# Logits and row maximum in one instruction, projections ahead of the first scores, products by high parts first, and moved expert loads, in a graph-attention and expert layer

### What does this kernel compute?

```python
q, k, v = [(xn @ W).reshape(8, n, 256) for W in (Wq, Wk, Wv)]      # xn = layernorm(x), n = 1354
a = einsum('hnd,hmd->hnm', q, k) * 256 ** -0.5 + adj + adj
a = where(adj == 0, -1e6, a)
a = where(adj == 0, 0, softmax(a, -1))
x = x + (einsum('hnm,hmd->hnd', a, v) -> (n, 8 * 256)) @ Wout
y = layernorm(x)
gate, idx = top_2(y @ Wg + bg)                                      # softmax over the two
x = x + y + sum of gate * (gelu(y @ W1[e] + b1[e]) @ W2[e] + b2[e]) over the two experts e
```

### What was edited?

Logits and maximum become one `tensor_tensor_reduce`, for which the bias and mask are scaled beforehand (on ScalarE, in the first head). The norm is made with a per-row scalar operand. All twelve projection groups of a head come ahead of its first scores, with other PSUM banks and another split of the three output groups. `attend` takes all matmuls with the high parts of the probabilities first, and waits for the low parts after them. Expert pieces are loaded between heads, with one more at the sixth tile. Whole experts are loaded later in the last head, and two stores move to ScalarE's queue.

```diff
-PG = [(0, 4), (4, 4), (8, T - 8)]
+PG = [(0, 4), (4, 3), (7, T - 7)]
-        PAIR = (4, 0, 2) * 2 + (4, 0) + (6, 4) * 3 + (6,)
+        PAIR = (4, 0, 2) * 2 + (4, 0, 6, 2, 4, 6) + (6, 4, 6)
...
# sync queue, turn
-                    sp.wait_ge(s["av_done"], i - 1)
+                    sp.wait_ge(s["av_hi_done"], i - 1)
                 sp.dma_start_transpose(probT[:, i % 2, 0, :]...)
                 sp.wait_ge(s["p_lo"], i + 1)
+                if t >= 2:
+                    sp.wait_ge(s["av_done"], i - 1)
                 sp.dma_start_transpose(probT[:, i % 2, 1, :]...)
...
             for h in range(H - 1):
                 for t in range(T):
-                    i = h * T + t
-                    if i >= 8 and i % 2 == 0 and (i - 8) // 2 < 4 * E:
-                        expert_piece((i - 8) // 2)
                     turn(h, t)
-                    if t == 2:
-                        wout(h + 1)
+                    if t == 5 and h > 0:
+                        expert_piece(piece)
+                        piece += 1
+                wout(h + 1)
+                for _ in range(min(4, 4 * E - piece)):
+                    expert_piece(piece)
+                    piece += 1
...
             h = H - 1
-            for t in range(3):
+            sp.wait_ge(s["proj_done"], GROUPS * h + 12)
+            expert_in(0)
+            for t in range(T):
                 turn(h, t)
-            for e in range(3):
-                expert_in(e)
-            for t in range(3, T):
-                turn(h, t)
-                if t == used + 1:
-                    expert_in(7)
+            expert_in(1)
+            expert_in(2)
             sp.wait_ge(s["qk_done"], T * H)
-            for e in range(3, 5):
-                expert_in(e)
-            experts_in(range(5))
-            sp.wait_ge(s["ynsp_lo"], T)
-            for rows, view in token_rows(yn_rows, ynsp.rearrange("p t s d -> p t (s d)")):
-                sp.dma_start(rows, view).then_inc(s["yn_stored"], 16)
+            expert_in(3)
             sp.wait_ge(s["acc_done"], T * H + 1)
             sp.dma_start(b2bc, b2.partition_broadcast(P)).then_inc(s["b2_loaded"], 16)
-            expert_in(5)
-            sp.wait_ge(s["base_ready"], 1)
-            for rows, view in token_rows(out, acc[:, :, :]):
-                sp.dma_start(rows, view).then_inc(s["base_stored"], 16)
-            sp.wait_ge(s["x_in"], 16 * (XR + 1))
-            expert_in(6)
-            experts_in(range(5, E))
+            for e in range(4, E):
+                expert_in(e)
+            experts_in(range(E))
...
# ScalarE
+            def bias_scaled(t):
+                act.wait_ge(s["masks_made"], t + 1)
+                copy(bias[:, t, :], bias[:, t, :], S_LOGIT / HALF).then_inc(s["masks_scaled"], 1)
             def head(h, first=False, last=False):
-                group(h, 0)
                 if not first:
                     probs(h - 1, T - 1)
-                group(h, 1)
-                if not first:
                     probs_hi(h - 1, T - 1)
-                for k in range(2, 8):
+                for k in range(8):
                     group(h, k)
...
-                group(h, 8)
-                group(h, 9)
+                for k in range(8, 12):
+                    group(h, k)
                 probs(h, 0)
-                group(h, 10)
-                group(h, 11)
-                probs_hi(h, 0)
                 for k in range(12, GROUPS):
                     group(h, k)
+                probs_hi(h, 0)
...
+                if t == T:
+                    act.wait_ge(s["ynsp_lo"], T)
+                    for rows, view in token_rows(yn_rows, ynsp.rearrange("p t s d -> p t (s d)")):
+                        A.dma_start(rows, view).then_inc(s["yn_stored"], 16)
...
+            act.wait_ge(s["base_ready"], 1)
+            for rows, view in token_rows(out, acc[:, :, :]):
+                A.dma_start(rows, view).then_inc(s["base_stored"], 16)
...
# VectorE
-                V.scalar_tensor_tensor(logits, flat[...], HALF / S_LOGIT, bias[:, t, :],
-                                       ALU.mult, ALU.add).then_inc(s["logits_done"], 1)
+                V.tensor_tensor_reduce(logits, flat[...], bias[:, t, :], HALF / S_LOGIT, -3.0e38,
+                                       ALU.add, ALU.max, col(rowmax, t)).then_inc(s["logits_done"], 1)
-                V.tensor_reduce(col(rowmax, t), logits, AX.X, ALU.max).then_inc(s["rowmax_ready"], 1)
-                dve.wait_ge(s["rowmax_ready"], i + 1)
-                V.scalar_tensor_tensor(norm[:], col(rowmax, t), 0.5 * HALF * MASKED, recip[:], ALU.is_gt, ALU.mult)
+                V.tensor_scalar(norm[:], col(rowmax, t), 0.5 * HALF * MASKED, recip[:], ALU.is_gt, ALU.mult)
...
+                for k in range(8, 12):
+                    group(h, k)
                 row_logits(h, 0)
-                group(h, 8)
                 row_shift(h, 0)
-                for k in range(9, 12):
+                for k in range(12, GROUPS):
                     group(h, k)
-                probs_lo(h, 0)
...
-                for k in range(12, GROUPS):
-                    group(h, k)
+                probs_lo(h, 0)
...
# TensorE, attend
                 pe.wait_ge(s["turned_hi"], 16 * (i + 1))
+                for c, k in enumerate(rows):
+                    for b in range(2):
+                        last = M.matmul(out_ps, probT[0:k, i % 2, 0, c * P:(c + 1) * P], vo[0:k, b, c, :], ...)
+                last.then_inc(s["av_hi_done"], 1)
                 pe.wait_ge(s["turned_lo"], 16 * (i + 1))
-                for c in range(T):
-                    last = three(ps[:, O_BANK[t % 2], 0:D], lambda a: probT[0:k, i % 2, a, c * P:(c + 1) * P],
-                                 lambda b: vo[0:k, b, c, :], c == 0, c == T - 1)
+                for c, k in enumerate(rows):
+                    last = M.matmul(out_ps, probT[0:k, i % 2, 1, c * P:(c + 1) * P], vo[0:k, 0, c, :], ...)
                 last.then_inc(s["av_done"], 1)
# TensorE, head
                 project(h, 6, first)
-                project(h, 7, first)
+                for k in range(7, 12):
+                    project(h, k, first)
                 scores(h, 0)
-                for k in range(8, 12):
-                    project(h, k, first)
                 for k in range(12, 15):
                     project_out(h, k)
```

More of the change, by code:

```diff
@@ L234, in build @@
             xn_ready xT_done xT_hi xT_lo b1_done b1_ready w_hi w_lo w_scaled w_lo_pool
-            tail_zero masks_made masks_ready pads_ready prob_pad
+            tail_zero masks_made masks_scaled masks_ready pads_ready prob_pad
             wo_free wo_loaded wo_hi proj_done proj_hi proj_lo
-            qk_done logits_done rowmax_ready shift_ready exp_done p_hi p_lo turned_hi turned_lo av_done recip_ready norm_ready acc_done
+            qk_done logits_done shift_ready exp_done p_hi p_lo turned_hi turned_lo av_hi_done av_done recip_ready norm_ready acc_done
             stage_free piece_loaded0 piece_loaded1 piece_hi piece_scaled piece_stored
@@ L362, in _ @@
             sp.wait_ge(s["prob_pad"], 1)
+            piece = 0
             for h in range(H - 1):
                 for t in range(T):
-                    i = h * T + t
-                    if i >= 8 and i % 2 == 0 and (i - 8) // 2 < 4 * E:
-                        expert_piece((i - 8) // 2)
                     turn(h, t)
-                    if t == 2:
-                        wout(h + 1)
[L371 to L374, removed]
+                    if t == 5 and h > 0:
[5 more added lines that the diff above has]
+                    piece += 1
+            assert piece == 4 * E
             def expert_in(e):
@@ L387, in _ @@
             h = H - 1
-            for t in range(3):
+            sp.wait_ge(s["proj_done"], GROUPS * h + 12)
+            expert_in(0)
+            for t in range(T):
                 turn(h, t)
-            for e in range(3):
-                expert_in(e)
-            used = -(-(we_end - at_bias) // (4 * N))
-            for t in range(3, T):
-                turn(h, t)
-                if t == used + 1:
-                    sp.wait_ge(s["logits_done"], T * h + used)
-                    expert_in(7)
-            sp.wait_ge(s["qk_done"], T * H)
-            for e in range(3, 5):
-                expert_in(e)
-            experts_in(range(5))
-            sp.wait_ge(s["ynsp_lo"], T)
-            for rows, view in token_rows(yn_rows, ynsp.rearrange("p t s d -> p t (s d)")):
-                sp.dma_start(rows, view).then_inc(s["yn_stored"], 16)
+                if t == 2:
+                    sp.wait_ge(s["piece_stored"], 16 * 4 * E)
+                    sp.dma_start(wg_sb, Wg.rearrange("(f p) e -> p f e", p=P)).then_inc(s["gate_in"], 16)
+                    sp.dma_start(bgbc, bg.partition_broadcast(P)).then_inc(s["gate_in"], 16)
+            expert_in(1)
+            expert_in(2)
+            sp.wait_ge(s["qk_done"], T * H)
+            expert_in(3)
```

(68 more changed lines are left out.)

### Where does the old version spend its time?

The page is one execution under the profiler, slowest core; times in us unless marked ns, Lnnn a source line. Parts: engine busy times, 40 slices in busy tenths (PEclk is TensorE's granted clock), DMA queues, the critical chain, the costliest instruction groups (busy, mean ns, idle before and its releaser), DMA issues.

```text
span 1191.8 us, 24599 instructions
## 1 busy us (share of the span) xinstructions
PE 1053.0 (88%) x9736; PEld 829.1 (70%) x9737; DVE 844.6 (71%) x1175; ACT 443.1 (37%) x679; POOL 347.9 (29%) x228
## 2 busy tenths in 40 slices
PE   1898889999999889989998999899897873999996
PEld 1766576668667756776687668666865653899895
DVE  6779965886688568756874787488556678666664
ACT  5342333442344233433343343334332343334332
POOL 1233340344044224420440245123000002354442
PEclk9899999999999999999999999999999885999998
DMA  7735441675277337824880687166317885533222
GB/s 282 277 52 94 91 115 43 154 172 122 38 175 173 70 84 171 169 66 86 183 169 19 148 175 150 36 138 132 62 25 258 182 206 188 159 51 48 48 45 23
DMA packets 287319, 145.34 MB, mean 122 GB/s; under 512 B 256426, under 2 KB 276114, under 8 KB 286076
## 3 DMA queue, kind: packets, MB, share of 16 engines
q1 hardware_dynamic: 277052, 119.64, 44.8%
q0 software_dynamic: 10176, 24.39, 8.1%
HBM read 56.94 MB, written 23.61 MB: 68 GB/s over the span
## 4 chain that ended last, share of the span: by engine, by line
DVE 39%; PE 37%; DMA 8%; issue 8%; ACT 6%; SPq 2%; DVEq 0%; POOLq 0%; ACTq 0%
PE ps L998 36%; DVE rowmax L696 10%; DVE arena L705 10%; DVE arena L690 9%; DMA arena<-arena 5%; DVE arena L739 3%; ACT arena L545 3%; ACT arena L521 3%; DVE norm L712 2%; DMA arena<-yn_rows_dram,arena 1%; SPq L348 1%; DVE arena L655 1%; DMA arena<-in_L_gnn_Wk_dram 1%; PE ps L1165 1%; DVE arena L724 0%
## 5 line engine op out<-in xcount | busy, mean ns | idle before, releaser
L998 PE MATMUL ps<-arena 128*128 128x256 f16 (+7 forms) x9474 | 1037.4, 271 | 94.2 <-DVE arena L739 38.6
L998 PEld LDWEIGHTS ps<-arena 128*128 128x128 f16 (+2 forms) x9474 | 813.9, 99 | 315.4 <-issue 68.1
L545 ACT ACTIVATE arena<-arena,shift 128x1354 f32<-128x1354 f32 x88 | 125.6, 1427 | 346.9 <-DVE arena L705 287.7
L690 DVE SCALAR_TENSOR_TENSOR arena<-ps,arena 128x1354 f32<-128x1354 f32 x88 | 137.9, 1567 | 108.9 <-ACT arena L545 65.6
L450 POOL TENSOR_TENSOR arena<-arena,wscale 128x1024 f32<-128x1024 f32 x32 | 62.6, 1956 | 426.2 <-DMA arena<-in_L_ffn_W_dram 416.6
L705 DVE TENSOR_TENSOR arena<-arena 128x1354 f16<-128x1354 f32 x88 | 163.6, 1859 | 29.6 <-ACT arena L521 18.1
L521 ACT ACTIVATE arena<-ps 128x678 f16<-128x678 f32 (+4 forms) x137 | 102.4, 751 | 209.1 <-PE ps L998 204.6
L739 DVE SCALAR_TENSOR_TENSOR arena<-ps,arena 128x678 f16<-128x678 f32 (+3 forms) x120 | 109.0, 914 | 96.0 <-ACT arena L521 96.0
L521 ACT ACTIVATE arena<-arena 128x1354 f16<-128x1354 f32 (+3 forms) x120 | 138.7, 1163 | 49.9 <-DMA arena<-arena 28.7
L696 DVE TENSOR_REDUCE rowmax<-arena 128x1 f32<-128x1354 f32 x88 | 137.5, 1562 | 2.7
L620 ACT ACTIVATE arena<-ps,b1T 128x128 f32<-128x128 f32 x232 | 65.8, 369 | 116.7 <-DVE arena L942 78.0
(11 more groups left out here) (128 smaller groups left out, 262.7 us busy)
## 6 DMA issues: line engine op xcount, KB each, us to landing
arena<-in_L_ffn_W_dram SPq DMA_DIRECT2D x32, 512.0 KB, 4.7
w_split_dram<-arena POOLq DMA_DIRECT2D x32, 512.0 KB, 3.5
arena<-w_split_dram SPq DMA_DIRECT2D x8, 2048.0 KB, 11.2
arena<-in_adj_dram SPq DMA_DIRECT2D x1, 4062.0 KB, 13.9
arena<-arena SPq DMA_TRANSPOSE x176, 3.8
arena<-in_L_gnn_Wk_dram SPq DMA_DIRECT2D x4, 512.0 KB, 9.1
arena<-in_L_gnn_Wq_dram SPq DMA_DIRECT2D x4, 512.0 KB, 12.3
arena<-in_L_gnn_Wv_dram SPq DMA_DIRECT2D x4, 512.0 KB, 15.5
```

The source lines that it names most:

```text
L545: A.activation(prob[:, 0:N], logits, ACT.Exp, bias=shift[:], scale=1.0 / HALF, accum_out=col(sums, t)).then_inc(s["exp_done"], 1)
L690: V.scalar_tensor_tensor(logits, flat[:, 512 * S_BANK[t % 2]:512 * S_BANK[t % 2] + N], HALF / S_LOGIT, bias[:, t, :], ALU.mult, ALU.add).t ...
L998: last = M.matmul(dst, lhs(a), rhs(b), start=start and n == 0, stop=stop and n == 2)
```

### How long did it take before?

| What | Value |
|---|---|
| time, median of 3 runs | 1192.7 us (1192.15 to 1193.22) |
| profiled execution | 1193.48 us, its span 1191.8 us |
| busy share of TensorE, VectorE, ScalarE, GpSimd | 88%, 71%, 37%, 29% |
| shares of the chain that ended last | VectorE 39%, TensorE 37%, DMA 8%, issue 8%, ScalarE 6% |
| TensorE idle at matmuls of L998 until VectorE's L739 (low part of a projection) | 38.6 us, 34 times, longest 1.9 |
| TensorE idle at matmuls of L998 until a DMA from arena to arena (transpose) | 27.1 us, 19 times, longest 11.0 |
| TensorE idle at matmuls of L998 until VectorE's L715 (accumulation) and L690 (logits) | 8.3 us and 5.0 us |
| L690 logits, L696 maximum, L705 low part, L712 norm, each 88 times | mean 1567, 1562, 1859, 562 ns |
| granted TensorE clock, mean | 0.972 |

### Did it help?

New time over old: 0.9561, so faster.

The changed kernel takes 1139.4 us (median of 4 runs, 1138.7 to 1140.2) against 1192.4 beside it on the same chip: ratio 0.9561, 95% interval 0.9549 to 0.9573, so 53 us faster. The profiled execution spans 1138.3 us against 1191.8.

The account below looks back on a forecast made before the run. It took attention as bound by TensorE with gaps opened by other engines, VectorE being the pace maker. Gains of 41 and 12 us less 3 made 50 us, 1143, set slightly lower at 1140 us, range 1115 to 1170.

Parts of the forecast that it names:

- VectorE paces the tiles: Inside a head: logits, separate maximum (1.56 us) and low part follow one another on VectorE, and a row's exponential waits for them.
- The fused instruction costs what the logits do: In each attention tile: fusing logits and maximum removes the separate maximum, 1.56 us a tile.
- The rival in which it costs 3 us more than the two that it replaces: In every tile: a fused instruction over 3 us dearer makes VectorE pace at 9 us, near 1320 us; slower 0.06.
- VectorE falls below TensorE's 7.0 us, so ten tiles a head give 0.3 us each, 3 us: Inside a head: without the separate maximum TensorE sets the pace, saving about 0.3 us a tile, 3 us a head.
- The new order and the moved expert pieces give 3 us at a head boundary: At head boundaries: scores ahead of the output product cover an eviction, moved pieces free transposes; about 3 us a head.
- The last head gives 12 us: Last head, second scores to last product's end: 91 us falls to 79 without three expert loads before a transpose.
- Scaling the mask on ScalarE costs nothing: Extra mask scaling falls on ScalarE, 37% busy, and adds no time.
- Late loads cost 3 us behind attention: Behind attention: expert loads come later and meet the row stores and gathers, a loss of 3 us.
- the sum, 50 us: Whole kernel: 41 us over seven heads plus 12 in the last head, minus 3 for later loads, giving 1143 us.

### Why the prediction came out right, and which of its terms were wrong

The main cause is the fused instruction. With logits and maximum as two instructions again, and all else as changed, the kernel took 1193.7 us, 0.3% above the kernel before (1189.7 beside it); with the fused instruction alone in the kernel before it took 1153.4 us, 3.0% less. The full change measured 4.4% less. The last accumulation of attention (us of the profiled executions) shows how the parts add:

| | Two instructions | Fused |
|---|---|---|
| old order and loads | 982.4 | 943.6 |
| new order and loads | 958.2 | 903.9 |

The fusion takes 38.8 us off attention in the old order and 54.3 in the new one. The rest of the change takes off 24.2 and 39.7, and then gives back some 25 us behind attention: from the last accumulation to the end it took 209.4 and 207.6 us with the old loads, 233.1 and 234.4 with the new. Without the fusion the rest is therefore worth nothing (slower by 0.3%): 23.9 of its 24.2 us lie in the last head, from which it takes the expert loads (114.5 to 90.6 us from first logits to last accumulation), and the same loads cost 23.7 us behind attention. With the fusion it takes 20.8 us off the last head and 3.3 off a head period.

Of the rest, the place of the expert pieces and the order by high parts were undone by themselves, and the stores together with the order of the late loads. The order of the projections, the last head without expert loads and the cheaper norm were not, so their shares aren't shown.

Point by point:

- *VectorE paces the tiles.* Right. It wasn't its busy time (71%) but a ring: logits, maximum and low part on VectorE, 1.58, 1.57 and 1.58 us in a row, then the exponential, which frees the single buffer of logits; 6.59 us a row, and about 8 where GpSimd slowed the low part. The two engines alternate, so neither looks full. With the fusion the ring is 1.55 us shorter: where TensorE left room, between the third and the fourth logits of a head, they came 5.04 to 5.07 us apart in six of the eight heads with the fusion alone.
- *The fused instruction costs what the logits do.* Right: 1567 ns against 1567, and 83 ns to read the maximum. The rival in which it costs 3 us more than the two that it replaces did not occur.
- *VectorE falls below TensorE's 7.0 us, so ten tiles a head give 0.3 us each, 3 us.* Right in its mechanism, too small. From second to last logits a head took 61.7 us before (mean of heads 1 to 6) and 55.8 after: 5.9 us. I put TensorE's need at 7.0 us a tile, which is right for scores and a product (7.04 measured). But the first products come three tiles late, so the nine intervals hold nine scores and seven products, 6.2 us each on the mean. VectorE's ring, 6.59 at best, was above that mean.
- *The new order and the moved expert pieces give 3 us at a head boundary.* Outside that stretch a head took 52.5 us before and 51.3 after, 1.2 us. But with the fusion alone, in the old order, it took 54.1 us there, so the rest of the change gave 2.7: near the 3 once the ring is short. The reason given holds for the evictions of projections: TensorE's waits for them were 38.6 us before, 36.5 with the fusion alone and 13.6 after. It doesn't hold for the moved pieces: with these spread again, the heads behind head 0 took 107.3 us against 107.1. TensorE's waits for transposes fell from 27.1 us to 1.3, but half of them were delays that the fusion removes (with it alone they were 13.6), and 8.5 us more were one wait in the last head. A head gained 7.1 us where I had 5.8.
- *The last head gives 12 us.* Mis-sized: from its second logits to its last accumulation it took 93.46 us before and 73.83 after, 19.6 us. I took the product of 33 matmuls at 969.67 for the last one; it was the last but one, and products ended at 979.8, 3.6 us later. And for the kernel after I put 5 us of latency ahead of the last product, where it waited 1.3 us.
- *Scaling the mask on ScalarE costs nothing.* Not shown. With the fusion and the scaling alone the first logits came 3.0 us later (58.4 us against 55.5), with the whole change 6.9 us later; head 0, where the scaling lies, gained far more than that. I counted head 0 like any other, with 5.8 us; from its second logits to those of the next head it gave 16.4 (126.9 to 110.5), since most of its rows had stood 9.2 us apart.
- *Late loads cost 3 us behind attention.* The term that failed most: 25.0 us. The store of the normalised rows was issued on ScalarE's queue behind up to seven loads of 2 MB each; its issue held ScalarE for 13.6 us and it landed 9.9 us after VectorE was ready for it. So the first gather of rows came 45.2 us behind the last accumulation instead of 22.5, and that is 22.7 of the 25.0. With the sync queue waiting for that store before it loads experts 4 to 7, the kernel took 1125.8 us, and 220.5 us from the last accumulation to the end, so this order gives back 14 of the 25 us. It leaves 11: the first gather came 26.7 us behind the last accumulation, and the first two gathers, now beside the loads, took about 7 us each instead of 2.9 and 2.8. With the stores back on the sync queue it was 1126.7 us, no better.

So the sum, 50 us against 53 measured, came out so near by luck, through two errors that cancel: attention gave 78.5 us where I had 53, and the path behind it took back 25 where I had 3.

The other parts are small: the expert pieces between the heads are worth about 9 us, 7 of them in head 0 (1148.4 us with the pieces spread again), and taking the products with the high parts first at most a few (1142.8 us without it, not told apart from 1139.4).

Why the low part was slow at times shows in the timeline of the kernel before:

```profile
475.08 2.13 POOL L454 TENSOR_TENSOR arena<-arena 128x1024 f16<-128x1024 f32 x1
475.41 0.15 DVE L698 TENSOR_SCALAR shift<-rowmax 128x1 f32<-128x1 f32 x1
475.49 3.14 DVE L705 TENSOR_TENSOR arena<-arena 128x1354 f16<-128x1354 f32 x1
```

Alone the low part takes 1.57 us, beside GpSimd's subtraction 3.14. The logits, which read PSUM and one tile of SBUF, had 1.56 to 1.57 us in all 88 executions, 25 of which ran beside a pass of GpSimd. The Trainium skill, SBUF — State Buffer, section "Who interferes with whom", says that a VectorE instruction with two SBUF inputs contends with a GpSimd instruction that reads SBUF, and that one with at most one SBUF input doesn't, outside the modes that use both of VectorE's port pairs. The trace agrees with both.

### What carries over to other kernels?

Where two engines hand one buffer to and fro, add up the ring, not the busy shares, and hold it against what the bound engine needs over the same stretch, including the tiles in which that engine has less to do. A pass taken out of such a ring shortens each round by its full length, until that bound is reached (6.59 to 5.04 us here, of which the tiles could use a part). The reorderings around the ring took 1.4 us off a head period while it held, and 3.3 us once it was short. When loads are moved off one path, ask which small transfer will stand behind them next.

### What did the runs show of the hardware that was not expected?

- Issuing a DMA can hold the issuing engine while others' loads are under way: the row store took ScalarE 13.6 us with seven loads of 2 MB issued within the 13 us before, 5.0 us with three, and the same two issues took the sync queue 0.9 to 1.2 us at other times. The Trainium skill, DMA: Bandwidth & Descriptors, section "Issuing engines are not separate DMA queues", says that DMAs of all engines run on the same 16 DMA engines and interleave, and that the time to initiate one is usually small relative to the DMA itself. The trace agrees with the first: from 903 to 925 us the 16 engines were busy all the time with 423 GB/s, and the store, though issued on ScalarE's queue, landed only at 942.6. It shows an exception to the second, with 13.6 of the 32 us from issue to landing.
- The norm of one value a row took 159 ns in the median and up to 3.05 us as a `scalar_tensor_tensor` of two SBUF tiles (49.4 us in 88 executions), and 213 to 217 ns as a `tensor_scalar` with the per-row operand (some 19 us). The median is longer, and the long waits are gone.
